# Two transformer layers on eight cores: moved pieces of the next sequence, more filling matmuls in the last

## The diff under test

Seven kinds of pieces get other steps: for the units 1 to 7 the turned tokens, q, the split of q, the split of k, the values and their routing columns (`xbr`), and the statistics and normalisation ahead of the router; of the experts' pieces `xgT` and the hidden layers `h`. In unit 3, whose preparation has steps of its own, the split of k keeps its step. In unit 8 each of the first eight pairs has two filling matmuls where it had one, and seven more follow the last turned maxima; these seven add zeros to `ps_pv` (`start=False`), as it holds sums by then.

```diff
--- before.py
+++ after.py
@@ -91,9 +91,9 @@
 
 
 PREPARE_BESIDE = [
-    (-74, ("load",)), (-60, ("stats", 0)), (-58, ("ln", 0)), (-44, ("xT", 0)), (-40, ("q",)),
-    (-32, ("qsplit",)), (-32, ("k",)), (-24, ("ksplit",)), (-14, ("xb",)), (-8, ("v", 0)),
-    (-4, ("v", 1)), (-11, ("rows", 0)), (-5, ("rows", 1)), (7, ("rows", 2)), (21, ("rows", 3)),
+    (-74, ("load",)), (-60, ("stats", 0)), (-58, ("ln", 0)), (-48, ("xT", 0)), (-44, ("q",)),
+    (-42, ("qsplit",)), (-32, ("k",)), (-27, ("ksplit",)), (-14, ("xb",)), (4, ("v", 0)),
+    (8, ("v", 1)), (-11, ("rows", 0)), (-5, ("rows", 1)), (7, ("rows", 2)), (21, ("rows", 3)),
 ]
 
 ROUTE = [(119, ("top",)), (121, ("equal",)), (123, ("rank",)), (125, ("argmax",)), (127, ("tally",))]
@@ -101,11 +101,11 @@
 ROUTE_OWN = [(116, ("stats", 2)), (118, ("ln", 2)), (128, ("xT", 2)), (132, ("logits",)), (135, ("top",)),
              (137, ("equal",)), (139, ("rank",)), (141, ("argmax",)), (143, ("tally",))]
 
-ROUTE_BESIDE = [(116, ("stats", 2)), (118, ("ln", 2))]
-
-EXPERTS = [(137, ("expl",)), (142, ("gate",)), (144, ("xg",)), (150, ("maskT",)), (164, ("xgT",))]
-HSTEP = ([2 * U + at for at in (40, 52)] + [n * U + at for n in (3, 4) for at in (0, 8, 16, 40, 52)]
-         + [5 * U + at for at in (0, 8, 16, 40)])
+ROUTE_BESIDE = [(118, ("stats", 2)), (120, ("ln", 2))]
+
+EXPERTS = [(137, ("expl",)), (142, ("gate",)), (144, ("xg",)), (150, ("maskT",)), (168, ("xgT",))]
+HSTEP = ([2 * U + at for at in (52, 60)] + [n * U + at for n in (3, 4) for at in (0, 12, 28, 40, 52)]
+         + [5 * U + at for at in (0, 12, 28, 40)])
 EXPERTS += [(at, ("h", n // 2, n % 2)) for n, at in enumerate(HSTEP)]
 
 YSTEP = {(t, a): (LAST - 1) * U + (36, 52, 69, 77, 85, 104, 118, 119)[2 * t + a] for t in range(NT) for a in range(2)}
@@ -170,14 +170,14 @@
 def pieces_of(unit):
     if unit == OWN + 1:
 
-        return sorted([(-START[unit] - 32, ("load",)), (40, ("xbr",))] + ATTENTION + PROJECT_BESIDE + PREPARE_BESIDE[1:]
+        return sorted([(-START[unit] - 32, ("load",)), (44, ("xbr",))] + ATTENTION + PROJECT_BESIDE + PREPARE_BESIDE[1:]
                       + ROUTE_BESIDE, key=lambda s: s[0])
 
-    late = {("stats", 0): -50, ("ln", 0): -47, ("xT", 0): -36, ("q",): -32, ("k",): -28, ("qsplit",): -28} if unit == OWN + 3 else {}
+    late = {("stats", 0): -50, ("ln", 0): -47, ("xT", 0): -36, ("q",): -32, ("k",): -28, ("qsplit",): -28, ("ksplit",): -24} if unit == OWN + 3 else {}
     beside = [(late.get(s[1], s[0]), s[1]) for s in PREPARE_BESIDE]
     return ((ATTENTION_LAST if unit == LAST else ATTENTION_RUN_OUT if unit == LAST - 1 else ATTENTION)
             + ([] if unit == LAST else PROJECT_BESIDE if halved("proj", unit) else PROJECT_LAST)
-            + (PREPARE_LAST + GATED if unit == LAST else PREPARE if unit == OWN else beside + [(40, ("xbr",))])
+            + (PREPARE_LAST + GATED if unit == LAST else PREPARE if unit == OWN else beside + [(44, ("xbr",))])
             + ([] if unit == LAST else ROUTE_OWN if unit == OWN else ROUTE if unit == LAST - 1 else ROUTE_BESIDE)
             + (EXPERTS + LATER if unit == OWN else []) + (WEIGHTS if unit == LAST - 1 else []) + WARM.get(unit, []))
 
@@ -1187,10 +1187,11 @@
                     last = te.transpose(ps[:, P * t:P * (t + 1)], src(t), ident[:])
                 last.then_inc(ps_filled, 1)
 
-            def keep_warm(n):
+            def keep_warm(n, fresh=True):
+
 
                 for _ in range(n):
-                    te.matmul(ps_pv[:], identb[:], zeros[:], start=True, stop=True)
+                    te.matmul(ps_pv[:], identb[:], zeros[:], start=fresh, stop=fresh)
 
             def event(name, unit):
 
@@ -1231,7 +1232,7 @@
                         pe.wait_ge(max_done, upto("pair", unit, u // PAIR) - S_RING)
                     scores = [(ps_s[place][:, a, :], qx[slot][ROWS * a:ROWS * (a + 1), h2, P * qt:P * (qt + 1)],
                                kx[slot][ROWS * a:ROWS * (a + 1), h2, :]) for a in range(2)]
-                    warm = 2 if unit == OWN and u < LAG else 1 if unit == LAST and u < LAST_LAG else 0
+                    warm = 2 if unit == OWN and u < LAG or unit == LAST and u < LAST_LAG else 0
                 else:
                     scores, warm = [], 0
                 at = turned_at(step)
@@ -1295,6 +1296,8 @@
                         pe.wait_ge(negparts_ready, 3 * upto("neg", unit, piece[1]))
                         te.transpose(ps[:, 0:P // 2].bitcast(BF16),
                                      negparts[:], identb[:]).then_inc(ps_filled, 1)
+                        if (piece, unit) == (("neg", H // PAIR - 1), LAST):
+                            keep_warm(7, fresh=False)
                     if kind == "open":
 
                         pe.wait_ge(*((xbc_ready, 1) if unit == LAST else (xb_ready, unit + 1)))
```

## The computation

```python
x = x + _L0_attn_ref(_layernorm(x), w_qkv, w_proj, b_proj)       # 16 heads of 8; softmax(q k^T / sqrt(8)) v
x = x + _L0_ffn_ref(_layernorm(x), Wr, br, W1, b1, W2, b2)       # top 1 of 8 experts
x = x + _L1_attn_ref(_layernorm(x), Wq, bq, Wk, bk, Wv, bv, Wo, bo)
x = x + _L1_ffn_ref(_layernorm(x), w_gate, w_up, w_down)         # fp4_linear: blocks of 16
...
logits = x @ Wr + br
idx = jnp.argmax(softmax(logits), axis=-1)
mask = jax.nn.one_hot(idx, E)
pos = jnp.cumsum(mask, axis=0) * mask          # over the tokens of all 8 sequences
mask = mask * (pos < C)                        # C = 8 * 512 / 8: a full expert drops later tokens
```

## Baseline

| | |
|---|---|
| time, median of 3 runs | 518.58 us (517.04 to 519.48) |
| the profiled execution's own time | 519.01 us |
| its span on the slowest core (core 2) | 517.3 us |
| spans of the other cores | 513.3 to 514.6 us |
| mean granted TensorE clock, core 2 and the others | 0.974 and 0.983 to 0.987 |
| busy on core 2: TensorE, VectorE, ScalarE, GpSimd | 468.1, 437.1, 352.6, 197.8 us |

### One profiled run, no edit

One profiled execution on the slowest core, in us unless ns is written; L12 is line 12 of the kernel. 1 busy time (PEld: TensorE's weight loads), 2 busy tenths in 40 slices (PEclk: granted clock), 3 DMA queues, 4 the chain that ended last, 5 costly groups with the idle time before them and its releaser, 6 DMA issues. The chain is left out here.

```text
span 517.3 us, 9622 instructions; the slowest of 8 cores (513.3 to 517.3 us)
## 1 busy us (share of the span) xinstructions
PE 468.1 (90%) x3060; PEld 148.3 (29%) x3066; DVE 437.1 (84%) x612; ACT 352.6 (68%) x737; POOL 197.8 (38%) x384
## 2 busy tenths in 40 slices
PE   6689899998999999999999999999998777998975
PEld 3122222232232233223222221322334531212533
DVE  5799998999899899889988998999995438894486
ACT  3028888788888878888887888888785121778221
POOL 5827233624644263254418335611135141111123
PEclk9899999999999999999999999999999977699899
DMA  1423311032022103201420320131000014000000
GB/s 41 97 60 109 85 35 33 11 80 68 2 58 67 35 4 89 56 16 36 112 53 3 87 53 22 31 73 36 3 13 1 1 28 96 3 2 3 1 1 20
DMA packets 25921, 20.99 MB, mean 41 GB/s; under 512 B 8392, under 2 KB 23440, under 8 KB 25872
## 3 DMA queue, kind: packets, MB, share of 16 engines
q1 hardware_dynamic: 24912, 19.59, 15.8%
q10 hardware_dynamic: 960, 0.79, 0.7%
HBM read 4.43 MB, written 0.26 MB: 9 GB/s over the span
## 5 line engine op out<-in xcount | busy, mean ns | idle before, releaser
L1500 DVE TENSOR_REDUCE negmax<-ps_s 128x2 f32<-128x1024 f32 x288 | 339.5, 1212 | 26.8 <-PE ps_s L1251 25.3
L1059 ACT ACTIVATE prob<-ps_ring 128x512 f32<-128x512 f32 x576 | 306.2, 602 | 59.0 <-PE ps_ring L1255 53.2
L1255 PE MATMUL ps_ring<-qkx 64*128 64x512 bf16 x576 | 186.1, 389 | 17.2 <-DVE negmax L1500 11.2
L1273 PE MATMUL ps_pv<-prob,vx 128*32 128x512 f32 (+1 forms) x1256 | 156.8, 576 | 1.0 <-ACT prob L1059 0.7
L1259 PE MATMUL ps_s<-qkx 64*128 64x512 bf16 x288 | 113.9, 395 | 5.7 <-DMA qkx<-parts 3.5
L1251 PE MATMUL ps_s<-qkx 64*128 64x512 bf16 x288 | 111.4, 387 | 0.0
L1255 PEld LDWEIGHTS ps_ring<-qkx 64*128 64x128 bf16 x576 | 41.7, 93 | 191.7 <-DVE negmax L1500 77.0
L686 POOL TENSOR_TENSOR negparts<-negmax,one 128x16 bf16<-128x16 f32 (+1 forms) x40 | 8.6, 214 | 172.5 <-DVE negmax L1500 167.7
L1193 PE MATMUL ps_pv<-zeros,identb 128*128 128x512 bf16 x119 | 35.9, 425 | 10.3 <-POOL identb L892 2.6
L1069 ACT ACTIVATE negT<-ps_ring 64x128 bf16<-64x128 bf16 (+1 forms) x38 | 10.3, 271 | 43.5 <-PE ps_ring L1296 42.6
L1273 PEld LDWEIGHTS ps_pv<-prob,vx 128*32 128x32 f32 x1256 | 25.9, 109 | 42.5 <-issue 35.9
(11 more groups left out here) (270 smaller groups left out, 441.2 us busy)
## 6 DMA issues: line engine op xcount, KB each, us to landing
qkx<-parts SPq DMA_DIRECT2D x204, 64.0 KB, 2.0
x_before<-in_x SPq DMA_DIRECT2D x8, 256.0 KB, 2.9
qkx<-negT SPq DMA_DIRECT2D x72, 8.0 KB
w_sb<-in_w SPq DMA_DIRECT2D x2, 512.0 KB
qkx<-zeros SPq DMA_DIRECT2D x28, 32.0 KB, 1.9
qkx<-parts ACTq DMA_DIRECT2D x12, 64.0 KB, 2.1
raw<-in_wd SPq DMA_DIRECT2D x1, 176.0 KB, 4.8
bqk<-in_bk SPq DMA_DIRECT2D x8, 0.1 KB
```

The costliest lines, as they stand in the source:

```text
L1059: sc.activation(prob[:, b % P_RING, hh, :], ps_side[bank], ACT.Exp).then_inc(copied[bank], 1)
L1255: te.matmul(ps_side[bank], kx[slot][rows, h2, P * kt:P * (kt + 1)], qx[slot][rows, h2, :], start=True, stop=True).then_inc(filled[bank], 1)
L1273: last = te.matmul(ps_pv[SQUARE * hh:SQUARE * (hh + 1), cols], window(unit % 2, kt, HG * g + hh), prob[:, b % P_RING, hh, cols], start=(g ...
L1500: ve.tensor_reduce(negmax[:, unit % 2, u + 1 - PAIR:u + 1], ps_s[pair_place(unit, u)][:], X, ALU.max, negate=True).then_inc(max_done, 1)
```

## On the chip

New time over old: 1.0354, so slower.

The changed kernel takes 536.44 us (median of 4 runs, 535.85 to 537.63) against 518.05 us for the kernel before (517.04 to 519.48 in 4 runs): a ratio of 1.0354, 95% interval 1.0324 to 1.0384, slower by 18.4 us. The slowest core (core 5) spans 535.8 us, the others 530.9 to 533.5 us.

What follows compares the result with a forecast made beforehand. The prediction took VectorE and TensorE to share the bound in a middle sequence (busy 42.24 and 45.26 of 46.00 us). Its terms were 518.6 - 3 - 1 - 0.3, about 514.3 us, with a range of 510.5 to 518.6.

Steps and rivals of the forecast that it cites:

- the one on the split of q: Middle sequences, GpSimd: split of q ten steps earlier, removing most of VectorE's 5.8 us `o_sb` wait and bringing negative maxima sooner.
- The other half of that step: Middle sequences: with the split of q out of its way, most of VectorE's `o_sb` wait, 5.8 us in total, goes.
- GpSimd's work cost nothing by its amount: Middle sequence: GpSimd, busy 19.72 of 46.00 us, costs time only where something waits for it.
- the one wait it weighed: VectorE waits for `o_sb` ahead of its last transpose, five times, 5.8 us in total, 1.2 us at the longest.
- 3 us from the `o_sb` wait: Middle sequences: 3 of VectorE's 5.8 us of waiting are saved, as TensorE, nearly full, partly takes up the rest.
- the sum: Whole kernel: 518.6 - 3 - 1 - 0.3, about 514.3 us.
- 1.3 us from the filling matmuls: Last sequence: perhaps 1 us from second filling matmuls holding the clock up, 0.3 us from seven after the last turned maxima.
- The seven matmuls at the end: After the last turned maxima, where the clock is 0.92 over 10 us: 0.3 us gained, little risk.
- The strongest way to the other side: Steps 4 to 20: crowding makes exponentials wait for ring buffers, clock falls as before: 519 us; within 0.5% 0.27, slower 0.11.

## Looking back

### Why the prediction was wrong

The forecast was 514.3 us, between 510.5 and 518.6, and the kernel took 536.44 us. The step that failed is the one on the split of q: putting it ten steps earlier, "ahead of the third split of maxima" (the second of its unit, at step 31), should "bring negative maxima sooner". It took for granted that the split can run where it is put. It cannot: it writes the three bfloat16 parts of q into the buffer `parts`, which still holds the rows of the running unit (the sequence being computed). The split of maxima behind it began later instead, in the unit read from the trace 3.7 us after its maxima were complete. The other half of that step held: VectorE's wait for the scaled output, `o_sb`, was gone.

- **The main cause.** GpSimd does its pieces in program order. The split of q now stands one step behind the piece that sends the last rows out of `parts`, and GpSimd stands idle ahead of it five times, 9.3 to 11 us each, with the split of the maxima of step 31 behind it. In the unit read from the trace the first 3.7 of 9.31 us went to q itself and the rest to the rows; those maxima were complete at 180.3 us and their split began at 184.03, and that unit took 3.5 us more than before. It showed in two ways: with the split of q alone back at its old step the kernel took 519.58 us, and with a second buffer for `parts` and every step kept it took 515.39 us. The three steps of turned tokens, q and its split alone made the kernel before take 536.66 us (one run). The Trainium skill, in "PSUM — Partial Sum Buffer", Engine vs sequencer instructions, says that GpSimd's queue is a strict first-in, first-out queue; the trace agrees: the split of the maxima began 3.7 us after its input was there, behind the split of q.

- **What stood on the path.** The prediction had GpSimd's work cost nothing by its amount, only where something waits for it. That held: its busy time stayed at 19.6 us a unit, against 19.7 before. But the one wait it weighed was VectorE's for `o_sb` (5.8 us in all); the wait that made the loss was one of GpSimd itself for a transfer, which no row of the waits before could show, as it did not exist there.

- **A second price.** TensorE ran dry behind the late maxima, and its granted clock fell. Busy time behind the late split of maxima, the kernel after:

```profile
170.00:184.00 14.00, 13.22 (x84) 3.10 (x81) 12.10 (x12) 11.71 (x24) 4.12 (x5) 1.00 0.19 44
184.00:190.00 6.00, 4.35 (x22) 1.12 (x23) 3.05 (x4) 2.63 (x6) 4.57 (x10) 0.72 0.02 4
190.00:196.00 6.00, 6.00 (x42) 2.11 (x43) 5.39 (x6) 4.84 (x11) 1.62 (x5) 1.00 0.01 3
```

  The granted clock is 0.72 from 184 to 190 us, part of it at the lower level of 1.2 GHz, behind 2.4 us in which TensorE waited for the parts of the maxima: a matmul of 512 columns took 0.60 us there and 0.39 us before the wait. Over the middle units of the kernel before it was 1.00. What the clock cost by itself was not separated from the wait.

- **3 us from the `o_sb` wait.** The mechanism was right, and the size was near once the split could run: with the buffer doubled and every step kept, units 1 to 6 took 272.72 us against 275.80 in the kernel before, 3.1 us less; as this holds all moves together, and VectorE got 4.0 us of other waits for the 5.8 it lost (unit 7 included), the agreement may in part be luck. The time fell by 2.1 us only (517.46 to 515.39). Unit 7 took 43.10 us against 42.31, a price of the other moved pieces that the sum had at nothing. That the second buffer itself gives the kernel before nothing is argued from its trace, in which the split of q never waits for rows; it was not run.

- **1.3 us from the filling matmuls.** Alone they changed nothing that the time shows (1.0012, 0.9985 to 1.0039). Early in the last unit the clock rose (mean of the cores 0.93 against 0.86 from 426 to 452 us) and the stretch up to the last maxima became 0.6 us shorter in the mean. The seven matmuls at the end, taken as a gain of 0.3 us with little risk, held the clock at 1.00 on four cores, where the stretch behind the last maxima took about 11.9 us; on the other four it fell to 0.83 and that stretch took 13.2 to 13.4 us, against 12.1 to 13.1 on the eight cores before. One execution of each shows this.

- **The strongest way to the other side** was told as ring buffers crowded by values, turned tokens and q, at 519 us. With these where the change put them and only the split of q back, the kernel took 519.58 us against 517.46 us. So the other moves cost some 2 us, whether by crowded ring buffers or otherwise is not shown; they have no part in the other 17.

### What to carry to other kernels

Before a piece is moved earlier in an in-order queue, list every wait in front of it, those on buffers it overwrites first, and look in the trace of the kernel before for when each is met; what the piece may gain is the distance to the last of them (here about 3 us, where the move was about 7). Whatever stands behind it in the same queue inherits the wait. If the place is right but the buffer is not free, a second buffer can turn the same schedule from a loss into a gain, here from 536.44 to 515.39 us.

### What the runs showed that was not expected

One idle stretch of 9.3 us on an engine that is busy 37% of the time lengthened a unit by 3.5 us: only what reached past the maxima counts (the split of q ended 3.7 us behind them). The last group of rows landed 5.8 us behind the maxima of its step (173.55 to 179.38), most of it six transfers issued one behind the other, about 0.65 us apart (173.57 to 177.52), ahead of the 1.86 us from the issue of the seventh to its landing. The Trainium skill, in "DMA: Bandwidth & Descriptors", Anatomy of one DMA, SWDGE (gpsimd) path, has a fixed cost of about 2.0 us for one DMA on another issuing path; the 1.86 us here, on SyncE's queue, are close to it, though in a later unit the same transfer took 2.95 us.
